# Ranks and lists of the first sixteen experts: chunks of 2, 6 and 8 experts in the place of 8 and 8

**Trace summary.** One profiled execution on the slowest core, in us unless ns is written; L12 is line 12 of the kernel. 1 busy time (PEld: TensorE's weight loads), 2 busy tenths in 40 slices (PEclk: granted clock), 3 DMA queues, 4 the chain that ended last, 5 costly groups with the idle time before them and its releaser, 6 DMA issues.

```text
span 453.6 us, 7430 instructions
## 1 busy us (share of the span) xinstructions
PE 336.1 (74%) x2651; PEld 243.4 (54%) x2651; DVE 273.7 (60%) x950; ACT 161.4 (36%) x315; POOL 240.1 (53%) x224
## 2 busy tenths in 40 slices
PE   6773779999999877867878776788666766668620
PEld 2431545788787644545546655665555554556510
DVE  5785968998887599847768797766532122221010
ACT  3340149665563477122414122243322222223300
POOL 3084007746554130000067876788888788888752
PEclk9978569999999989989889788898986789987865
DMA  6538973000000302363112322333323333333321
GB/s 183 134 86 251 299 239 83 2 3 1 1 2 1 124 1 73 87 183 118 48 43 43 45 40 48 38 48 48 45 41 52 48 41 44 49 49 46 43 20 17
DMA packets 39474, 31.37 MB, mean 69 GB/s; under 512 B 7681, under 2 KB 34599, under 8 KB 39439
## 3 DMA queue, kind: packets, MB, share of 16 engines
q1 hardware_dynamic: 27055, 21.23, 15.9%
q0 software_dynamic: 12384, 9.68, 15.0%
HBM read 18.94 MB, written 11.95 MB: 68 GB/s over the span
## 4 chain that ended last, share of the span: by engine, by line
PE 33%; DVE 19%; POOL 19%; issue 10%; DMA 8%; ACT 4%; SPq 4%; POOLq 0%; DVEq 0%; ACTq 0%
POOL out_dram L642 11%; DVE arB L1519 5%; POOL arC L628 5%; PE ps L1018 4%; DMA arC<-rows,rowi 4%; PE ps L1028 4%; PE ps L785 4%; PE ps L796 4%; PE ps L786 3%; PE ps L728 3%; SPq L534 2%; POOL ohl L564 2%; PE ps L835 2%; PE ps L754 2%; DMA cf<-in_const_f 1%
## 5 line engine op out<-in xcount | busy, mean ns | idle before, releaser
L642 POOL DMA_INDIRECT out_dram<-arC,toki x64 | 104.6, 1634 | 30.4 <-issue 15.5
L1634 DVE TENSOR_SCALAR arC<-ps,arC 128x128 f32<-128x128 f32 x64 | 19.5, 346 | 97.5 <-PE ps L1028 90.5
L1018 PE MATMUL ps<-arC,arA 128*128 128x256 f32 (+1 forms) x192 | 65.9, 483 | 15.5 <-ACT arC L1221 15.5
L628 POOL DMA_INDIRECT arC<-rows,rowi x64 | 64.3, 1005 | 23.5 <-issue 18.3
L1028 PEld LDWEIGHTS ps<-arA,arC 128*128 128x128 f32 (+1 forms) x384 | 59.9, 232 | 5.6 <-issue 2.6
L1229 ACT ACTIVATE arC<-ps,bup 128x256 f32<-128x256 f32 (+1 forms) x96 | 43.1, 473 | 47.8 <-PE ps L1018 47.6
L1028 PE MATMUL ps<-arA,arC 128*128 128x128 f32 (+1 forms) x384 | 59.2, 315 | 0.8 <-DVE arC L1634 0.8
L1018 PEld LDWEIGHTS ps<-arC,arA 128*128 128x128 f32 (+1 forms) x192 | 37.4, 214 | 30.2 <-ACT arC L1221 23.6
L1221 ACT ACTIVATE arC<-ps 128x256 f32<-128x256 f32 x32 | 12.3, 384 | 89.2 <-PE ps L1005 89.2
L1519 DVE SCALAR_TENSOR_TENSOR arB<-arB,cand 128x288 bf16<-128x288 f32 x84 | 39.1, 517 | 1.0
L600 POOL TENSOR_TENSOR arB<-arB,rq 128x512 f32<-128x512 f32 x18 | 18.8, 1042 | 35.5 <-issue 18.9
(11 more groups left out here) (258 smaller groups left out, 675.7 us busy)
## 6 DMA issues: line engine op xcount, KB each, us to landing
out_dram<-arC SPq DMA_DIRECT2D x16, 256.0 KB, 2.2
arA<-in_w_up SPq DMA_DIRECT2D x1, 1364.0 KB
arA<-in_w_down SPq DMA_DIRECT2D x1, 1360.0 KB
arA<-factors SPq DMA_DIRECT2D x6, 216.0 KB
rows<-arB SPq DMA_DIRECT2D x1, 1024.0 KB
arC<-rows,rowi POOLq DMA_INDIRECT x64, 2.6
out_dram<-arC,toki POOLq DMA_INDIRECT x64, 3.3
arA<-factors SPq DMA_DIRECT2D x6, 144.0 KB
```

Of the source, the lines that this page charges most:

```text
L628: pool.indirect_dma_start(xg[:, e % 4, h, :], None, table, bass.IndirectOffsetOnAxis(ap=rowi[:, 2 * e + h:2 * e + h + 1], axis=0))\
L642: pool.indirect_dma_start(out, bass.IndirectOffsetOnAxis(ap=toki[:, 2 * n + h:2 * n + h + 1], axis=0), eo[:, n % 4, h, :], None, compute_o ...
L1018: mm(ps[0:n, 1 + k, 0:CAP], wup[:, e // GS, k * P:k * P + n], xgT[:, e % 2, :], start=True, stop=True).then_inc(up_ready, 1)
```

**Timings so far.**

| what | before |
|---|---|
| median of 3 runs | 456.3 us (456.14 to 457.1) |
| the profiled execution, time / span | 455.6 us / 453.6 us |
| mean granted TensorE clock | 0.867 |
| busy: PE / DVE / ACT / POOL | 336.1 / 273.7 / 161.4 / 240.1 us |
| chain that ended last | PE 33%, DVE 19%, POOL 19%, issue 10%, DMA 8% |

**Task.**

```python
# tok, attn and layernorm left out; h: (16, 512, 128)
def ffn(x):                                  # x = layernorm(h)
    xf = x.reshape(8192, 128)
    Sm = softmax(xf @ W_router + b_router)   # (8192, 32)
    G_ek, idx_ek = top_k(Sm.T, 256)          # each expert takes 256 tokens
    tok_g = xf[idx_ek].reshape(8, 4, 256, 128)
    up = einsum('gjkh,ghf->gjkf', tok_g, W_up) + b_up[:, None, None, :]
    act = silu(up).reshape(32, 256, 341)
    Eout = einsum('ekf,efh->ekh', act, W_down) + b_down[:, None, :]
    y = zeros((8192, 128)).at[idx_ek.reshape(-1)].add((G_ek[..., None] * Eout).reshape(-1, 128))
    return y.reshape(16, 512, 128)
out = h + ffn(layernorm(h))
```

**Change tried.** The 32 experts are taken in five chunks, of 2, 6, 8, 8 and 8 experts, in the place of four of 8: `scanned`, `ranks`, `chosen`, `blocks`, `firsts` and `placed` work on the columns of one chunk (64 for each expert). VectorE lists experts 0 and 1 from the first chunk (their row numbers ahead of the next chunk's scan, their tokens behind it), then takes the chunk of experts 2 to 7 and lists experts 2 and 3; the chunk of experts 8 to 15 follows, and its `firsts` and `blocks` stand inside the loop over the experts, behind `scaled(0)` and `up(1)`. On TensorE `ranks(2)` of that chunk stands ahead of `down(0)`. The token rows of the last four sequences are made two in a round in the rounds 12 and 13 of the search, without fillers there, instead of one in a round and two behind the marks. Fillers are added in the last round, between the chunks, and ahead of the first expert's up matmuls.

```diff
         TILES4 = [(4 * k, min(4, NB - 4 * k)) for k in range(5)]
         TOTALS = (5, 5)
-        SECOND = {10: 2, 12: 3}
+        CHUNKS = ((0, 2), (2, 8), (8, 16), (16, 24), (24, 32))
+        SECOND = {10: 3, 12: 4}
         LISTED = {0: 2, 1: 3, 3: 4, 5: 5, 7: 6, 8: 7, 11: 8} | {e: e // 2 + 3 for e in range(13, E - 6, 2)}
         SPREAD = (4, 5)
-        RANKS, SUMS = (4, 5, 5, 5), (5, 7, 7, 7)
+        RANKS, SUMS = (4, 0, 5, 5, 5), (5, 1, 7, 7, 7)
         MARKS = ((0, 1, 2, 3), (5, 7, 5, 7))
+
+        def half_of(k):
+            return CHUNKS[k][0] // EH
+
+        def cols_of(k):
+            e0, e1 = CHUNKS[k]
+            return slice((e0 - EH * half_of(k)) * NTT, (e1 - EH * half_of(k)) * NTT)
+
+        def width_of(k):
+            return (CHUNKS[k][1] - CHUNKS[k][0]) * NTT
+
...
             def ranks(k):
-                c = slice(k % 2 * 512, k % 2 * 512 + 512)
-                o = ps[:, RANKS[k], :]
-                pe.wait_ge(dve_marks, k // 2 * 2 + 2)
-                pe.wait_ge(act_marks, k // 2 * 2 + 2)
-                pe.wait_ge(needs_ready, k // 2 + 1)
-                if k == 1:
+                c, n = cols_of(k), CHUNKS[k][1] - CHUNKS[k][0]
+                e0 = CHUNKS[k][0] - EH * half_of(k)
+                o = ps[:, RANKS[k], 0:width_of(k)]
+                pe.wait_ge(dve_marks, 2 * half_of(k) + 2)
+                pe.wait_ge(act_marks, 2 * half_of(k) + 2)
+                pe.wait_ge(needs_ready, half_of(k) + 1)
+                if k == 2:
                     pe.wait_ge(blocks_copied, 2)
-                if k >= 2:
-                    pe.wait_ge(pd_ready, k + 1)
+                if k >= 3:
+                    pe.wait_ge(pd_ready, k)
                 mm(o, cbv("tiebig"), eqT[:, c], start=True, stop=False)
                 mm(o, cbv("gtbig"), gtT[:, c], start=False, stop=False)
-                mm(o.rearrange("p (e t) -> p e t", e=8), cbv("onesb")[0:EH],
-                   dneed[:, 8 * (k % 2):8 * (k % 2) + 8].unsqueeze(2).broadcast_to([EH, 8, NTT]), start=False, stop=False)
+                mm(o.rearrange("p (e t) -> p e t", e=n), cbv("onesb")[0:EH],
+                   dneed[:, e0:e0 + n].unsqueeze(2).broadcast_to([EH, n, NTT]), start=False, stop=False)
                 pe.wait_ge(eq_summed, k + 1)
                 mm(o, cbv("onesb"), eqS[:, c], start=False, stop=True).then_inc(rank_ready, 1)
             def blocks(k):
-                c = slice(k % 2 * 512, k % 2 * 512 + 512)
+                e0, e1 = CHUNKS[k]
+                n = e1 - e0
                 pe.wait_ge(places_ready, k + 1)
-                if k >= 1:
+                if k >= 3:
                     pe.wait_ge(blocks_copied, 2 * k)
-                e8 = slice(8 * k, 8 * k + 8)
-                mm(ps[:, SUMS[k], 0:8], cbv("before"), cq[:, e8], start=True, stop=True)
-                mm(ps[:, SUMS[k], 8:16], cbv("shift"), cq[:, e8], start=True, stop=True).then_inc(blocks_ready, 1)
-                mm(ps[:, RANKS[k], :], cbv("diff"), pin[:, c], start=True, stop=True).then_inc(place_diffs, 1)
+                mm(ps[:, SUMS[k], 0:n], cbv("before"), cq[:, e0:e1], start=True, stop=True)
+                mm(ps[:, SUMS[k], 8:8 + n], cbv("shift"), cq[:, e0:e1], start=True, stop=True).then_inc(blocks_ready, 1)
+                mm(ps[:, RANKS[k], 0:width_of(k)], cbv("diff"), pin[:, cols_of(k)], start=True, stop=True)\
+                    .then_inc(place_diffs, 1)
             spin(5, 4)
             for k in range(ROUNDS):
                 total(0, k)
-                if k < ROUNDS - 1:
+                if k < ROUNDS - 3:
                     token_rows(k)
                     spin(4, 4)
+                elif k < ROUNDS - 1:
+                    token_rows(2 * k - ROUNDS + 3)
+                    token_rows(2 * k - ROUNDS + 4)
+                else:
+                    spin(3, 4)
             thresholds(0)
             total(0, ROUNDS)
             marks(0)
-            token_rows(B - 2)
             spin(5, 4)
             ranks(0)
-            token_rows(B - 1)
-            spin(4, 0)
+            spin(3, 3)
             blocks(0)
-            spin(2, 0)
+            spin(3, 3)
             def slots(gr):
                 if gr == 0:
                     pe.wait_ge(token_rows_copied, B)
-                if gr >= 1:
+                else:
                     pe.wait_ge(tokens_listed, gr)
                 pe.wait_ge(steps_ready, 2 * gr + 2)
                 pe.wait_ge(pd_ready, 1 if gr == 0 else gr // 4 + 2)
-                pe.wait_ge(blocks_copied, 8 if gr >= 9 else 6 if gr == 8 else 4 if gr >= 2 else 2)
+                pe.wait_ge(blocks_copied, 10 if gr >= 9 else 8 if gr == 8 else 6 if gr >= 2 else 2 * gr + 2)
...
                 last.then_inc(down_ready, 1)
             slots(0)
+            spin(9, 3)
             ranks(1)
-            spin(8, 0)
+            spin(6, 3)
+            blocks(1)
+            spin(3, 3)
             slots(1)
-            spin(6, 0)
+            spin(3, 3)
             pe.wait_ge(experts_loaded, 5 * 16)
             pe.wait_ge(ones_ready, 1)
+            pe.wait_ge(pd_ready, 2)
+            pe.wait_ge(blocks_copied, 4)
             gathered(0)
+            spin(2, 3)
             up(0)
             gathered(1)
-            blocks(1)
+            ranks(2)
             down(0)
             for e in range(E):
                 if e + 1 < E:
                     up(e + 1)
+                if e == 0:
+                    blocks(2)
                 if e in SECOND:
                     ranks(SECOND[e])
                 if e >= 1:
...
             def placed(k):
                 act.wait_ge(place_diffs, k + 1)
-                for e0, e1 in ((0, 2), (2, 8)) if k == 0 else ((0, 8),):
-                    A_(pd[:, 8 * k + e0:8 * k + e1, 0:NTT],
-                       ps[:, RANKS[k], e0 * NTT:e1 * NTT].rearrange("p (e t) -> p e t", t=NTT), ACT.Copy)\
-                        .then_inc(pd_ready, 1)
-
-            copied(0, B - 2)
+                e0, e1 = CHUNKS[k]
+                A_(pd[:, e0:e1, 0:NTT], ps[:, RANKS[k], 0:width_of(k)].rearrange("p (e t) -> p e t", t=NTT), ACT.Copy)\
+                    .then_inc(pd_ready, 1)
+
+            copied(0, B)
             act.wait_ge(table_written, 18 * 16)
             marked(0)
-            copied(B - 2, B)
             A_(dum3, lnv2[:, 0:1], ACT.Silu)
             placed(0)
+            placed(1)
...
             def scanned(k):
-                c = slice(k % 2 * 512, k % 2 * 512 + 512)
-                dve.wait_ge(dve_marks, k // 2 * 2 + 2)
-                dve.wait_ge(act_marks, k // 2 * 2 + 2)
-                vec.tensor_tensor_scan(eqS[:, c], cbv("carry"), eqT[:, c], 0.0, ALU.mult, ALU.add)\
+                c = cols_of(k)
+                dve.wait_ge(dve_marks, 2 * half_of(k) + 2)
+                dve.wait_ge(act_marks, 2 * half_of(k) + 2)
+                vec.tensor_tensor_scan(eqS[:, c], cbv("carry")[:, 0:width_of(k)], eqT[:, c], 0.0, ALU.mult, ALU.add)\
                     .then_inc(eq_summed, 1)
             def chosen(k):
-                c = slice(k % 2 * 512, k % 2 * 512 + 512)
+                c, w = cols_of(k), width_of(k)
+                e0, e1 = CHUNKS[k]
                 dve.wait_ge(rank_ready, k + 1)
-                done(vec.tensor_scalar(gtT[:, c], ps[:, RANKS[k], :], 0.5 - BIG, None, ALU.is_lt))
-                done(vec.tensor_tensor_scan(pin[:, c], cbv("carry"), gtT[:, c], 0.0, ALU.mult, ALU.add))
-                vec.tensor_copy(cq[:, 8 * k:8 * k + 8], pin[:, c].rearrange("p (e t) -> p e t", e=8)[:, :, NTT - 1])\
+                done(vec.tensor_scalar(gtT[:, c], ps[:, RANKS[k], 0:w], 0.5 - BIG, None, ALU.is_lt))
+                done(vec.tensor_tensor_scan(pin[:, c], cbv("carry")[:, 0:w], gtT[:, c], 0.0, ALU.mult, ALU.add))
+                vec.tensor_copy(cq[:, e0:e1], pin[:, c].rearrange("p (e t) -> p e t", e=e1 - e0)[:, :, NTT - 1])\
                     .then_inc(places_ready, 1)
             def firsts(k):
+                e0, e1 = CHUNKS[k]
+                n = e1 - e0
                 dve.wait_ge(blocks_ready, k + 1)
-                vec.tensor_copy(bx[:, 8 * k:8 * k + 8], ps[:, SUMS[k], 0:8]).then_inc(blocks_copied, 1)
-                vec.tensor_copy(pd[:, 8 * k:8 * k + 8, NTT], ps[:, SUMS[k], 8:16]).then_inc(blocks_copied, 1)
+                vec.tensor_copy(bx[:, e0:e1], ps[:, SUMS[k], 0:n]).then_inc(blocks_copied, 1)
+                vec.tensor_copy(pd[:, e0:e1, NTT], ps[:, SUMS[k], 8:8 + n]).then_inc(blocks_copied, 1)
                 dve.wait_ge(blocks_copied, 2 * k + 2)
...
                 done(vec.tensor_reduce(sv, lp.rearrange("p b h c -> p (b h) c"), AX.X, ALU.add))
                 vec.tensor_tensor(as3(rowi[:, 4 * gr:4 * gr + 4]), as3(sv), v[:, :, :, 2 * NTT + 1], ALU.add)\
                     .then_inc(slots_listed, 1)
+
+            def listed_tokens(gr):
+
                 done(vec.tensor_reduce(tv, lm.rearrange("p b h c -> p (b h) c"), AX.X, ALU.add))
```

(34 more changed lines are left out.)

**Predicted.** Up to the first gather, one serial VectorE and TensorE chain bounds the kernel; VectorE's search, then GpSimd's DMAs pace the rest. Gather 1.9 to 2.9 us earlier, about 1.1 given back, count 0.6 to 1.6 earlier: 455.1 us, range 453.3 to 456.7.

**Effect.** The kernel now needs 0.81% less time.

The changed kernel is faster by 0.8%: median 452.92 us of 14 runs against 457.12 us of 14 runs of the kernel before, ratio 0.9919 with a 95% interval of 0.9893 to 0.9944. By that ratio it is 3.7 us of 457.12, between 2.6 and 4.9. The profiled execution took 453.49 us, with a span of 451.5 us.

A forecast was written before the change was run, and what follows sets the result against it.

The forecast's parts named there:

- The first gather: Start of the first expert's gather, at 229.13 us before; claimed to come 1.9 to 2.9 us earlier, at 226.2 to 227.2.
- the forecast terms: Ahead of the first gather: first ranks end 0.7 or 1.7 us earlier by clock; shorter compare and second scan give 1.2.
- the gain of the moved rows: On TensorE behind the marks, token rows (1.33 us) precede the first ranks; ranks were to end 0.7 to 1.7 us earlier.
- the shorter compare and scan: VectorE's compare and second scan behind the first ranks, claimed to shrink from 1.92 to about 0.65 us, giving 1.2 us.
- What is given back: Between first gather and second search: chunk-of-six work, later ranks and `firsts`; only the search count's delay was sized, about 1.1 us.
- the forecast 0.6 to 1.6: How many us earlier the next search count was to start, after what is given back.
- The fillers: Before the first up matmuls (2.93 us against 1.46 for the second expert's); holding the clock may gain another 1.4 us.
- the sum: Earlier first gather less what is given back, up to the next search count: 0.6 to 1.6 us earlier than before.
- the ranks of experts 8 to 15 ahead of the first down: On TensorE inside the expert loop, named among what is given back; no time of its own given.
- That the gain reaches the end: From the second search's count, VectorE's search then GpSimd's indirect DMAs pace the kernel; the lead of 0.6 to 1.6 us should last.

**Why the prediction was wrong in size and right in direction.**

The forecast was 455.1 us, 1.2 us faster than the 456.3 then known, by an earlier first gather of which a part is given back. Measured were 452.92 us against 457.12 in the same runs, 3.7 us faster (2.6 to 4.9): the direction was right, the gain a third of the measured one, and the median lies just below the range that was given (453.3 to 456.7).

Where a moment is given from here on, it is counted from the end of the first search, at which VectorE writes the diagonal of thresholds; profile lines, and times said to be of the span, count from the span's start. The "first count" is VectorE's first count of the second search, with which the loop over the experts gets under way.

**The main cause.** The changed kernel starts its loop over the experts about 2 us earlier: the first count comes at 22.9 and 23.4 us in two traces, against 24.8 and 25.5 before. Three parts of the change have to come together for it: the narrow first chunk, the moved token rows and the fillers. Without the fillers ahead of the first expert that count came at 25.5; with the token rows put back behind the marks it came at 25.7; with the chunks of 2, 6 and 8 alone, without the other two parts, at 26.9. With the token rows moved and chunks of 8 as before it came at 24.2, which keeps a part of the lead. None of these four kernels could be told from the kernel before by its time (ratios 0.9985, 0.9989, 1.0024 and 0.9982, each with about 0.004 to either side).

**The first gather: right in size.** It was forecast 1.9 to 2.9 us earlier and came 2.7 earlier (11.33 against 14.01; 3.0 in the second pair of traces), by the forecast terms: the first ranks 1.4 us earlier, as they now stand neither behind a sequence's token rows on TensorE nor behind VectorE's scans of 512 columns, and VectorE's compare and scan on the narrow chunk in 0.71 us in the place of 1.92. For the scan the changed kernel's trace shows 0.42, 0.96 and 1.22 us on 128, 384 and 512 columns, about 2.1 ns for each further column; the compare takes 0.29, 0.56 and 0.69 us, 1.05 ns for each. The Trainium skill, in "DVE: opcode table, instruction layouts, handler registers and perf-mode slots", section "6. Datapath and trigger behaviour", says that the built-in scan runs at half throughput; the trace agrees, with 2.1 against 1.05 ns.

**The table load: not seen.** The forecast explained the gain of the moved rows by TensorE alone. ScalarE stood there too: in the kernel before it copies the last token rows, loads the table for Silu and then copies the place differences, for which the first slots wait. ScalarE's timeline before:

```profile
223.59 0.60 ACT L1188 ACTIVATE arC<-ps 128x512 f32<-128x512 f32 x1 [2.39 <-PE ps L900]
224.21 1.28 ACT L1212 ACT_TABLE_LOAD   x1
225.50 0.20 ACT L1212 ACTIVATE dum<-lnv 128x1 f32<-128x1 f32 x1
225.61 0.64 ACT L1204 ACTIVATE arB<-ps 128x128 bf16<-128x128 f32 x2
```

In the kernel before this ends as VectorE's own chain does, so it shows as no wait, and moving the load alone was worth nothing there (first gather at 14.8, against 14.0 and 14.9). But it is a second chain that holds the slots: with the narrow chunk and the rows put back the first gather fell back by 2.9 us to 14.2, and moving the table load ahead of the copies gave 1.2 of them back, to 13.0. The remaining 1.7 us are mostly TensorE's, which makes the rows ahead of the first ranks: the compare that takes these ranks starts 1.4 us later than in the changed kernel (7.64 against 6.22).

The time from this compare to the first gather shows the second chain without the chance differences ahead of it. It is 6.38 us in both traces before, 6.35 with only the table load moved, 6.32 with only the rows moved, and 6.38 with the narrow chunk but the rows left where they were. With the narrow chunk and the table load moved it is 5.38, and in the changed kernel 5.11. So the 1.2 us that the forecast took from the shorter compare and scan came only because moving the rows also brought the table load out of the way. The copies behind the earlier load needed no load of their own. The Trainium skill, "ScalarE: Activation LUTs", section "Table sets: the hidden batching unit", says that cheap functions such as copy are in every set; the trace with the load moved ahead, with one load at 218.60 us of its span and the copies behind it, agrees.

**What is given back: the mis-sized term.** The forecast took 1.1 us for the `firsts` of experts 8 to 15 ahead of the first count, by letting VectorE wait for the second expert's up matmuls. Measured, the time from scaling to count grew from 0.53 to 0.91 us, by 0.4. VectorE was itself the last to arrive: in the changed kernel's trace it was in the scan of that chunk until 238.8 us of the span and scaled at 238.94; TensorE had begun the second up at 238.01, so the up (1.46 us) was over by the time that the scaling (0.60 us) was done. The stretch from the first slots to the first scaling grew by another 0.4 us (13.29 to 13.70). So 2.68 less 0.41 less 0.38 gives 1.9 us at the first count, above the forecast 0.6 to 1.6. The forecast's own terms, 1.9 to 2.9 less 1.1, give 0.8 to 1.8; it names nothing for the other 0.2.

**The fillers: undersized, and left out of the sum.** The forecast gave the held clock 1.4 us, from the first up matmuls alone, as a thing that may come, and its sum goes without it. It came: the first up matmuls took 1.56 us in the place of 2.93, at a granted clock of 1.00 from the slots to the scaling. It is worth 2.1 to 2.6 us at the first count (22.9 and 23.4 against 25.5 without the fillers): there, at a mean granted clock of 0.68, the turn of the gathered rows and the ranks of experts 8 to 15, now between the first up and the first down, run slowly as well.

Nor did the sum price what works against this. The forecast named the ranks of experts 8 to 15 ahead of the first down, but gave no time for them, nor for the compare and scan behind them, which now stand ahead of the first scaling as well. From the first gather to the first scaling it is 10.3 us before, 10.7 in the changed kernel and 13.0 without the fillers. So the sum's nothing for this stretch was nearly right by luck: new work of about 2.7 us at the lower clock, and fillers that took back 2.3 of it.

**That the gain reaches the end: held, with a remainder open.** The two pairs of traces lead by 2.0 us on average at the first count and by 2.9 at the end (238.5 and 238.1 before, 234.6 and 236.2 after, from the end of the search). From the first count on both kernels do nearly the same work; the changed one takes 211.7 and 212.8 us for it in two traces, the one before 213.7 and 212.6. Over all ten traces this part ran from 211.2 to 213.7. Whether the chunks make it about a us shorter, or chance in the granted clock does, is not settled: of the six traces with chunks of 2, 6 and 8 five took 211.2 to 212.8 and one 213.3, the four with chunks of 8 all took 212.6 to 213.7. The timed 3.7 us (2.6 to 4.9) less the 2.0 at the first count leave 1.7 (0.6 to 2.9) whose cause stays open.

**What to carry to other kernels.**

When a serial head is shortened, look for the chains that end at the same moment as the one that shows: here ScalarE's copy, table load and copy ended together with VectorE's scans. From the compare to the first gather, narrowing the scans alone or moving the rows alone left 6.38 and 6.32 us of the 6.38 before; both together left 5.11. Look also at the clock of an engine that waits in such a head: without filler matmuls the whole gain of the earlier gather (2.5 us) was lost again before the first result. Where executions stray by more than the effect, count from an event just ahead of the change, and trace each kernel twice.

**What the runs showed of the hardware that was not expected.**

The same kernel met the end of its first search in another phase of the granted clock from one execution to the next. In one trace of the kernel before TensorE made the marks at a granted clock of 0.50 (1.2 GHz) and the fillers ahead of the first ranks at 1.00 (2.4 GHz); in the other the marks ran at 1.00, falling to 0.84 on average in their second half, and these fillers at 0.61. The compare of the first ranks came at 7.6 and 8.5 us from the end of the search in these two traces, and at 6.2 and 6.7 in two of the changed kernel, with the same instructions ahead of it in each pair. So a head of 25 us strayed by 0.5 to 0.9 us by itself.
